# Flamingo block with a selective scan: the low halves of the shared MLP's weights made by TensorE and ScalarE instead of VectorE, in link 0

## The chip, the core and the metric

The kernel runs as one program on one core of a Trainium2 chip. The metric is the device time of one launch in microseconds (us). Its five engines are named here as the profile names them: PE (TensorE, with PEld for its weight loads), DVE (VectorE), ACT (ScalarE), POOL (GpSimd) and SP (SyncE, which in this kernel only issues transfers; SPq is its queue).

## What is computed

Four sequences ("links", `B = 4`) of 512 tokens and 512 channels pass through a gated selective scan over a context, and then through a mixture of experts with a shared MLP:

```
def step(state, xs):
    d_t, B_t, C_t, u_t = xs
    dA = jnp.exp(d_t[..., None] * A)
    state = state * dA + (d_t * u_t)[..., None] * B_t[:, None, :]
    y_t = jnp.einsum('ben,bn->be', state, C_t)
...
y = (y + D[None, :, None] * u) * jax.nn.silu(z)
x = x + jnp.tanh(g_xattn[0]) * y                       # z is the layernorm of x
...
shared = jnp.einsum('ti,hi->th', jax.nn.silu(h @ sh_gate_w.T) * (h @ sh_up_w.T), sh_down_w)
out = routed_top2_of_8_experts(h) + jax.nn.sigmoid(h @ shared_gate_w.T) * shared
x = x + jnp.tanh(g_ffn[0]) * out                       # h is the layernorm of the new x
```

The scan has 16 states for each of 512 channels. The shared MLP has 1408 hidden units, in 11 chunks of 128 (`CH = 11`).

## The kernel before

**Units.** The scan of a link runs as 32 units (`SL = 32`, counted here from 0). Unit `u` takes channel tile `e = u % 4` (128 channels on the partitions) and a pair of states `t = u // 4`. In each unit POOL multiplies the input by B (`inject`, L1680, 128x1024, into `dbu[e % 2]`), ACT makes two decays exp(delta*A) into PSUM, DVE scans them and then multiplies the states by C (`readout`, L1303, 128x1024), and PE adds the two products to the accumulator `acc` with an fp32 identity matmul each (`y_add`, L611; in units 0 to 3 also L608 for the skip term). Each step waits by semaphore for the step before; `inject(u)` waits for the scan of unit `u - 2`, since there are two `dbu` buffers, and the readout of unit `u` waits for `y_add(u - 2)` through `y_pe`.

**Two decay schemes.** Links 1 to 3 (`decays`, L976, and `scan`, L1293) use two PSUM banks, `ps[0]` and `ps[1]`: each state of the pair has its own 128x512 exponential and its own 128x512 scan, and the exponential of unit `u + 1` may begin once the scan of the same bank in unit `u` has ended. Link 0 (`decay_psum`, L963 and L964, and `scan_pair`, L1282) uses four banks, a pair for even and a pair for odd units (`da_bank0`), with one scan over 128x1024 elements; a decay of zero at the seam, written once, keeps the two states apart. It can do so since the banks `ps_gu`, which the shared MLP needs in links 1 to 3, are free in link 0.

**Weights of the MLP.** The matmuls of the shared MLP run in fp16 with each weight split in a high and a low half: high = fp16(64 w), low = fp16(64 w - high). Link 0's scan prepares them for all 11 chunks: SP loads chunk `c` as fp32 into `w32[c % 2]` (768 KB, `load_raw`, L390), ACT writes the high half to `wup` and `wdown` (`split_early`, L1029 and L1030, behind the decays of unit 3c-1), DVE writes the low half (`split_low`, L1309 and L1311, between the scan and the readout of unit 3c), and SP stores both (768 KB, `store_split`, L394 and L395) and then loads the raw chunk c+2. `split_early(c)` waits for the raw chunk and for the store of chunk c-2, which used the same buffer. Chunk 0 is done before the scan. In the same stretch SP loads B and C of the next state pair every four units (`load_bc`, L387, 1024 KB), and ACT normalises and squashes z behind the decays of units 6 to 13 (`z_row`, L912, and `squash_z`, L917). DVE multiplies z in units 14, 16, 17 and 19 (`silu_z`, L1225).

**Order.** There is no planner: each engine runs its own hand-written list in order, and an instruction whose semaphore is not there holds back all that is behind it on its engine. `extra_in` names the units in which DVE has other work between scan and readout; POOL's injection two units later then waits for that readout too. Behind link 0's scan stand its residual, norm and router with the projections of link 1 (`between(0)`), and then the scans of links 1 to 3 with the MLP beside them.

## Time and profile before

| what | value |
|---|---|
| median of 3 runs | 1186.2 us (1185.58 to 1187.29) |
| the profiled execution, its own time | 1186.63 us |
| its span, first to last instruction | 1184.8 us |
| busy over the span: PE, DVE, ACT, POOL | 1022.0, 833.8, 613.7, 513.3 us |
| granted TensorE clock, mean over the span | 0.915 of full |

Busy times are sums over stages with different limits, so a stage has to be looked at by itself. Link 0's scan runs from 45.44 us to 175.49 us of the span. In a timeline, a row gives the start, the duration, the engine, the line, the operation, the tiles written and read and how many instructions are merged; DVE instructions that follow each other overlap by some 0.1 us, so the distance between starts says what an instruction costs and not its duration. The scan rows are named TENSOR_TENSOR_SCAN. An fp32 matmul of 128x512 shows as two instructions.

### The profile page before, as it was taken

What the parts mean: (1) busy time and instruction counts of PE and PEld (TensorE: products, weight loads), DVE (VectorE), ACT (ScalarE), POOL (GpSimd) and SP (SyncE); (2) the same over time, 40 slices, a digit from 0 to 9 for tenths busy, and PEclk for the clock granted to TensorE, in tenths of its full rate; (3) what the DMA queues carried; (4) which work ended last, traced back from release to release, by engine and by line L of the source; (5) the groups of instructions that cost most, each with busy time, mean ns of one, the idle gap of its engine ahead of it and who ended that gap; (6) DMA issues with size and microseconds to landing.
All of it is one profiled execution on the core that took longest, in us unless ns stands there. A gap on an engine that the chain in (4) does not pass through costs nothing.

```text
span 1184.8 us, 14272 instructions
## 1 busy us (share of the span) xinstructions
PE 1022.0 (86%) x4608; PEld 507.2 (43%) x4609; DVE 833.8 (70%) x1112; ACT 613.7 (52%) x868; POOL 513.3 (43%) x268
## 2 busy tenths in 40 slices
PE   7456577799999999999999998888998999999960
PEld 4112122444443544444444443453445666666630
DVE  6899998889998679998679999427673222222253
ACT  4664425677765567674738766423353334334320
POOL 0376661377880347892147887111011111111255
PEclk9698878599999799999889999979998999999985
DMA  5365531353321454432335342539444222222358
GB/s 201 122 223 184 182 130 45 116 195 129 124 93 63 133 184 138 154 109 78 106 97 196 134 138 86 194 111 388 162 164 140 83 89 80 79 89 85 100 179 283
DMA packets 56512, 165.55 MB, mean 140 GB/s; under 512 B 7616, under 2 KB 8128, under 8 KB 55440
## 3 DMA queue, kind: packets, MB, share of 16 engines
q1 hardware_dynamic: 48192, 132.96, 32.5%
q0 software_dynamic: 8272, 31.99, 8.4%
q8 instruction: 25, 0.41, 0.1%
q14 instruction: 23, 0.19, 0.1%
HBM read 134.26 MB, written 36.96 MB: 145 GB/s over the span
## 4 chain that ended last, share of the span: by engine, by line
PE 61%; DVE 19%; issue 8%; ACT 6%; DMA 4%; POOL 2%; DVEq 0%; POOLq 0%; SPq 0%; ACTq 0%
PE ps_gu L670 13%; PE acc L802 12%; PE acc L611 10%; PE acc L692 8%; PE ps_gu L827 6%; DVE land L1293 5%; DVE land L1282 4%; PE ps L632 2%; DVE w L1303 2%; PE ps_gu L580 2%; DVE land L1207 2%; DVE land L1303 2%; POOL land L1754 2%; PE ps L790 2%; ACT L1018 1%
## 5 line engine op out<-in xcount | busy, mean ns | idle before, releaser
L1680 POOL TENSOR_TENSOR land<-land 128x1024 f32<-128x1024 f32 x124 | 372.2, 3008 | 211.5 <-DVE land L1267 97.2
L670 PE MATMUL ps_gu<-xh,wup 128*128 128x512 f16 x704 | 219.6, 382 | 17.4 <-ACT mbuf L1018 11.5
L1293 DVE TENSOR_TENSOR_SCAN land<-ps,land 128x512 f32<-128x512 f32 x192 | 223.4, 1203 | 0.4
L611 PE MATMUL acc<-w,ident 128*128 128x512 f32 x384 | 186.7, 609 | 8.6 <-DVE w L1303 8.6
L976 ACT ACTIVATE ps<-land,amat 128x512 f32<-128x512 f32 x192 | 129.7, 687 | 109.0 <-DVE land L1293 108.6
L802 PE MATMUL acc<-land,wup 128*128 x936 | 154.7, 316 | 0.0
L670 PE MATMUL ps_gu<-xl,wup 128*128 128x512 f16 x352 | 134.2, 381 | 0.0
L1303 DVE TENSOR_TENSOR w<-land 128x1024 f32<-128x1024 f32 x96 | 129.6, 1350 | 6.0 <-PE acc L611 4.4
L611 PE MATMUL acc<-land,ident 128*128 128x512 f32 x128 | 80.2, 765 | 61.1 <-DVE land L1303 60.9
L1739 POOL DMA_INDIRECT xst<-x_dram,listed x39 | 38.7, 993 | 200.3 <-PE ps L790 199.7
L670 PEld LDWEIGHTS ps_gu<-xh,wup 128*128 128x128 f16 x704 | 69.1, 98 | 122.8 <-issue 48.4
L611 PEld LDWEIGHTS acc<-w,ident 128*128 128x128 f32 x384 | 74.7, 196 | 80.5 <-issue 55.3
L802 PEld LDWEIGHTS acc<-land,wup 128*128 128x128 f16 x936 | 89.3, 99 | 42.0
L1507 DVE COPY wup<-ps 128x768 f16<-128x768 f16 x39 | 21.8, 558 | 106.0 <-PE ps L816 106.0
L827 PE MATMUL ps_gu<-land,wup 128*128 x351 | 82.1, 379 | 0.8 <-DVE wup L1507 0.8
L611 PEld LDWEIGHTS acc<-land,ident 128*128 128x128 f32 x128 | 26.8, 232 | 114.3 <-DVE land L1303 92.9
L1692 POOL TENSOR_TENSOR xl<-land,xh 128x512 f16<-128x512 f32 x16 | 18.7, 1197 | 127.4 <-ACT xh L996 127.4
L692 PE MATMUL acc<-wdown,land 128*128 128x512 f16 x252 | 66.9, 425 | 4.8 <-DMA wdown<-down_split 3.8
L1052 ACT ACTIVATE hhi<-mbuf 128x352 f16<-128x352 f32 x39 | 19.4, 497 | 89.5 <-DVE mbuf L1497 89.5
L1497 DVE SCALAR_TENSOR_TENSOR mbuf<-mbuf,acc 128x352 f32<-128x352 f32 x39 | 20.3, 520 | 57.7 <-PE acc L802 57.7
L670 PEld LDWEIGHTS ps_gu<-xl,wup 128*128 128x128 f16 x352 | 34.6, 98 | 48.5 <-issue 16.3
L827 PEld LDWEIGHTS ps_gu<-land,wup 128*128 128x128 f16 x351 | 34.3, 98 | 37.0 <-issue 0.9
(199 smaller groups left out, 1543.0 us busy)
## 6 DMA issues: line engine op xcount, KB each, us to landing
land<-bc_dram SPq DMA_DIRECT2D x32, 1024.0 KB, 5.4
wup<-up_split SPq DMA_DIRECT2D x44, 512.0 KB, 3.4
y_dram<-wdown SPq DMA_DIRECT2D x39, 256.0 KB, 2.0
w<-w_raw SPq DMA_DIRECT2D x11, 768.0 KB, 6.3
wdown<-down_split SPq DMA_DIRECT2D x32, 256.0 KB, 2.7
land<-x_up POOLq DMA_DIRECT2D x10, 704.0 KB, 8.1
y_dram<-w_raw SPq DMA_DIRECT2D x24, 256.0 KB, 3.7
up_split<-wup SPq DMA_DIRECT2D x11, 512.0 KB, 2.7
```

Of the source, the lines that this page charges most:

```text
L580: last = pe.matmul(ps_y[e % 2][:], win[:, k, e * P:(e + 1) * P], ctxb[:, k, :], start=(k == 0), stop=(k == KT - 1))
L611: last = pe.matmul(acc[:, e, :], ident[:], slots[:, e % 2, n, :], start=False, stop=(n == 1 and u >= SL - ET), skip_group_check=True)
L670: last = pe.matmul(bank[:], wup[:, slot, at:at + P], rhs[:, k, :], start=(n == 0), stop=(n == UPS // 2 - 1), skip_group_check=True)
L692: last = pe.matmul(acc[:, m, :], lhs[:, P * m:P * (m + 1)], down_tile(slot, low), start=(c == 0 and n == 0), stop=(c == CH - 1 and n == 2) ...
L802: last = pe.matmul(bank, xgt[:, slot, (ET * xlow + k) * P:(ET * xlow + k + 1) * P], wall[:, bass.ds(e, 1), at:at + I_MOE].rearrange("p a b ...
L827: last = pe.matmul(ps_y[slot][:], ht[:, slot, (KH * hlow + k) * P:(KH * hlow + k + 1) * P], wall[:, bass.ds(e, 1), at:at + DI].rearrange(" ...
L976: act.activation(ps[n], delta[:, e, :], ACT.Exp, scale=amat[:, e, 2 * t + n:2 * t + n + 1])\
L1282: ve.tensor_tensor_scan(st[:, e % 2, :, :].rearrange("p n l -> p (n l)"), da_bank0[e % 2].rearrange("p n l -> p (n l)"), dbu[:, e % 2, :, ...
L1293: ve.tensor_tensor_scan(st[:, e % 2, n, :], ps[n], dbu[:, e % 2, n, :], 0.0, ALU.mult, ALU.add).then_inc(s["scan_n"], 1)
L1303: ve.tensor_tensor(slots[:, e % 2, :, :], st[:, e % 2, :, :], bc[:, t % 2, 2:4, :], ALU.mult)\
L1680: pool.tensor_tensor(dbu[:, e % 2, :, :], du[:, e:e + 1, :].broadcast_to([P, 2, L]), bc[:, t % 2, 0:2, :], ALU.mult).then_inc(s["dbu_ready ...
L1739: pool.indirect_dma_start(xst[:, i % 2, :], None, x16_dram, rows(ap=listed[:, i:i + 1], axis=0))\
```

## The change

The low halves of chunks 1 to 10 are taken from DVE. PE forms raw - high/64 for a block of 512 columns in a PSUM bank of `ps_gu`: an fp32 matmul of the raw block by the identity and an fp16 matmul of the high half by `minus16`, the identity times -1/64 (`weight_low`). A chunk has three blocks, so there are 30 (`LOWS`), one in each of the units 1 to 30, ahead of `y_add(u)` on PE. ACT empties the bank into the low half, times 64, two units after the matmul (`weight_low_out(u - 3)` behind the decays of unit u). Since `ps_gu` is now in use, link 0 takes the decay scheme of the other links, with two banks, two exponentials and two scans of 512 a unit. `split_early` moves from unit 3c-1 to unit 3c-2. On SP, the load of raw chunk c+2 and then the store of chunk c stand at step 3c+2 instead of 3c (store first), on `low_ps` and `low_out`; the last store, of chunk 10, stands behind the load of link 1's x, and the loads of the first two split chunks of link 1 behind link 1's B and C. POOL waits for a readout in units 16, 18, 19 and 21 only.

```
-        return u % 3 == 0 or u in GATE_UNITS_0
+        return u in GATE_UNITS_0
...
+        minus16 = sb("minus16", [P, P], F16)
...
+        LOWS = 3 * (CH - 1)
+        def low_block(c, j):
+            i = c % 2
+            raw = w32[:, i, 512 * j:512 * (j + 1)]
+            if j < 2:
+                return raw, wup[:, i, 512 * j:512 * (j + 1)], wup[:, i, UPW + 512 * j:UPW + 512 * (j + 1)]
+            return raw, wdown[:, i, 0:DNW], wdown[:, i, DNW:2 * DNW]
...
-        da_bank0 = [ps_01[:], ps_gu[:]]
...
+            def next_raw(c):
+                after(sp, s["low_ps"], 3 * (c - 2))
+                load_raw(c)
...
-                sp.wait_ge(s["prep_lo"], c + 1)
+                if c == 0:
+                    sp.wait_ge(s["prep_lo"], 1)
+                else:
+                    sp.wait_ge(s["low_out"], 3 * c)
...
-            load_raw(2)
+            next_raw(2)
...
-                if u % 3 == 0 and 0 < u:
+                if u % 3 == 2 and 2 < u:
...
-                    store_split(c)
...
-                        load_raw(c + 2)
-            sp.wait_ge(stored[0], 32 * S_OF[0])
-            sp.wait_ge(stored[1], 32 * S_OF[1])
-            load_up(0)
-            load_up(1)
+                        next_raw(c + 2)
+                    store_split(c)
...
+            store_split(CH - 1)
...
+            sp.wait_ge(stored[0], 32 * S_OF[0])
+            sp.wait_ge(stored[1], 32 * S_OF[1])
+            load_up(0)
+            load_up(1)
...
-                        pe.wait_ge(s["scan_done"], SL)
+                        pe.wait_ge(s["low_out"], 3 * (CH - 1))
...
+            def weight_low(n):
+                c, j = 1 + n // 3, n % 3
+                raw, high, low = low_block(c, j)
+                if n == 0:
+                    pe.wait_ge(s["dtv_ok"], ET)
+                    pe.wait_ge(s["const_dve2"], 5)
+                if j == 0:
+                    pe.wait_ge(s["prep_hi"], c + 1)
+                after(pe, s["low_out"], n - 1)
+                pe.matmul(ps_y[n % 2][:], ident[:], raw, start=True, stop=False, skip_group_check=True)
+                pe.matmul(ps_y[n % 2][:], minus16[:], high, start=False, stop=True, skip_group_check=True)\
+                    .then_inc(s["low_ps"], 1)
...
+                if 1 <= u <= LOWS:
+                    weight_low(u - 1)
...
-            def decay_psum(u):
-                t, e = u // ET, u % ET
-                after(act, s["scan_done"], u - 1)
-                to = da_bank0[e % 2]
-                act.activation(to[:, 0, :], delta[:, e, :], ACT.Exp, scale=amat[:, e, 2 * t:2 * t + 1])
-                act.activation(to[:, 1, 1:L], delta[:, e, 1:L], ACT.Exp, scale=amat[:, e, 2 * t + 1:2 * t + 2])\
-                    .then_inc(s["da_ready"], 1)
...
-                    act.wait_ge(s["lg_ok"], bb)
+                    after(act, s["lg_ok"], bb)
+                    act.wait_ge(s["ids_ok"], 1)
...
-                    after(act, s["scan_n"], 2 * (SL * (bb - 1) + u - 1) + n + 1)
+                    after(act, s["scan_n"], 2 * (SL * bb + u - 1) + n + 1)
...
+            def weight_low_out(n):
+                c, j = 1 + n // 3, n % 3
+                raw, high, low = low_block(c, j)
+                act.wait_ge(s["low_ps"], n + 1)
+                act.activation(low, ps_y[n % 2][:], ACT.Copy, scale=WS).then_inc(s["low_out"], 1)
...
-                if u < ET:
-                    act.wait_ge(s["delta_ok"], u + 1)
-                if u == 0:
-                    act.wait_ge(s["da_zero"], 2)
-                decay_psum(u)
-                if u % 3 == 2 and u // 3 + 1 < CH:
+                decays(0, u)
+                if u >= 3:
+                    weight_low_out(u - 3)
+                if u % 3 == 1 and u // 3 + 1 < CH:
...
+            weight_low_out(LOWS - 1)
...
-            def scan_pair(u):
-                e = u % ET
-                ve.wait_ge(s["da_ready"], u + 1)
-                injected(0, u)
-                ve.tensor_tensor_scan(st[:, e % 2, :, :].rearrange("p n l -> p (n l)"),
-                                      da_bank0[e % 2].rearrange("p n l -> p (n l)"),
-                                      dbu[:, e % 2, :, :].rearrange("p n l -> p (n l)"),
-                                      0.0, ALU.mult, ALU.add).then_inc(s["scan_done"], 1)
...
-                ve.wait_ge(s["da_n"], 2 * (SL * (bb - 1) + u) + n + 1)
+                ve.wait_ge(s["da_n"], 2 * (SL * bb + u) + n + 1)
...
-                if bb == 0:
-                    ve.wait_ge(s["scan_done"], u + 1)
-                else:
-                    ve.wait_ge(s["scan_n"], 2 * (SL * (bb - 1) + u + 1))
+                ve.wait_ge(s["scan_n"], 2 * (SL * bb + u + 1))
...
+            ve.tensor_scalar(minus16[:], ident16[:], -1.0 / WS, None, ALU.mult).then_inc(s["const_dve2"], 1)
...
-            ve.tensor_copy(row_id[:], ps[0][:, 0:P])
-            ve.wait_ge(s["dtv_ok"], ET)
-            for n in range(2):
-                ve.memset(da_bank0[n][:, 1, 0:1], 0.0).then_inc(s["da_zero"], 1)
+            ve.tensor_copy(row_id[:], ps[0][:, 0:P]).then_inc(s["ids_ok"], 1)
...
-                scan_pair(u)
-                if u % 3 == 0 and u > 0:
-                    split_low(u // 3)
+                scan(0, u, 0)
+                scan(0, u, 1)
...
-                if bb == 0:
-                    after(pool, s["scan_done"], u - 1)
-                else:
-                    after(pool, s["scan_n"], 2 * (SL * (bb - 1) + u - 1))
+                after(pool, s["scan_n"], 2 * (SL * bb + u - 1))```

How the lists move, at three places. DVE, units 6 to 8 of link 0, before (L1282 is the scan, L1309 and L1311 the low halves, L1303 the readout):

```order
L1282 SCALAR_TENSOR_TENSOR land<-ps,land 128x1024 [waits dbu_ready,da_ready]
L1309 SCALAR_TENSOR_TENSOR wup<-w,wup 128x1024 [waits prep_hi]
L1311 SCALAR_TENSOR_TENSOR wdown<-w,wdown 128x512
L1303 TENSOR_TENSOR land<-land 128x1024 [waits y_pe,scan_done]
L1282 SCALAR_TENSOR_TENSOR land<-ps_gu,land 128x1024 [waits dbu_ready,da_ready]
L1303 TENSOR_TENSOR land<-land 128x1024 [waits y_pe,scan_done]
```

The same units after (L1315 is the scan, L1322 the readout):

```order
L1315 SCALAR_TENSOR_TENSOR land<-ps,land 128x512 [waits dbu_ready,da_n]
L1315 SCALAR_TENSOR_TENSOR land<-ps,land 128x512 [waits da_n]
L1322 TENSOR_TENSOR land<-land 128x1024 [waits y_pe,scan_n]
L1315 SCALAR_TENSOR_TENSOR land<-ps,land 128x512 [waits dbu_ready,da_n]
L1315 SCALAR_TENSOR_TENSOR land<-ps,land 128x512 [waits da_n]
L1322 TENSOR_TENSOR land<-land 128x1024 [waits y_pe,scan_n]
```

Every unit of DVE now reads scan, scan, readout. ACT, units 8 to 10, before (L963 and L964 are the decays, L1029 and L1030 the high halves, L912 and L917 the work on z):

```order
L963 ACTIVATE ps<-land,amat 128x512 [waits scan_done]
L964 ACTIVATE ps<-land,amat 128x511
L1029 ACTIVATE wup<-w 128x1024 [waits stored1,raw_in1]
L1030 ACTIVATE wdown<-w 128x512
L912 ACTIVATE land<-land,shift,rstd 128x512 [waits shift_ok]
L963 ACTIVATE ps_gu<-land,amat 128x512 [waits scan_done]
L964 ACTIVATE ps_gu<-land,amat 128x511
L912 ACTIVATE land<-land,shift,rstd 128x512 [waits shift_ok]
L963 ACTIVATE ps<-land,amat 128x512 [waits scan_done]
L964 ACTIVATE ps<-land,amat 128x511
L917 ACTIVATE land<-land 128x512 [waits z_ok]
```

Units 9 to 10 and the decays of unit 11 after (L1002 are the decays, L1063 empties a low block, L1055 and L1056 are the high halves, L951 squashes z):

```order
L1002 ACTIVATE ps<-land,amat 128x512 [waits scan_n] x2
L1063 ACTIVATE wup<-ps_gu 128x512 [waits low_ps]
L946 ACTIVATE land<-land,shift,rstd 128x512 [waits shift_ok]
L1002 ACTIVATE ps<-land,amat 128x512 [waits scan_n] x2
L1063 ACTIVATE wup<-ps_gu 128x512 [waits low_ps]
L1055 ACTIVATE wup<-w 128x1024 [waits stored0,raw_in0]
L1056 ACTIVATE wdown<-w 128x512
L951 ACTIVATE land<-land 128x512 [waits z_ok]
L1002 ACTIVATE ps<-land,amat 128x512 [waits scan_n] x2
```

Here the wait for a store and a raw chunk stands in unit 10 between the decays of units 10 and 11, and a block is emptied in each unit. SP's transfers, steps 6 to 9 before (L394 and L395 store a chunk, L390 loads a raw one, L387 loads B and C):

```order
L394 DMA up_split<-wup 128x2048 [waits prep_lo]
L395 DMA down_split<-wdown 128x1024
L390 DMA w<-w_raw 128x1536
L387 DMA land<-bc_dram 128x2x1024 [waits dbu_ready,prod_ready]
L394 DMA up_split<-wup 128x2048 [waits prep_lo]
L395 DMA down_split<-wdown 128x1024
L390 DMA w<-w_raw 128x1536
```

Steps 8 to 12 after (L411 and L412 store, L400 loads a raw chunk, L397 loads B and C):

```order
L397 DMA land<-bc_dram 128x2x1024 [waits dbu_ready,prod_ready]
L400 DMA w<-w_raw 128x1536 [waits low_ps]
L411 DMA up_split<-wup 128x2048 [waits low_out]
L412 DMA down_split<-wdown 128x1024
L400 DMA w<-w_raw 128x1536 [waits low_ps]
L411 DMA up_split<-wup 128x2048 [waits low_out]
L412 DMA down_split<-wdown 128x1024
L397 DMA land<-bc_dram 128x2x1024 [waits dbu_ready,prod_ready]
```

At step 8 a load of B and C, a raw chunk and a store now follow each other, and the store is last.

## Rows read from the trace of the kernel before

**Rows 1.** Window: stretch, length, busy PE, PEld, DVE, ACT, POOL, clock, DMA share, GB/s

```profile
45.44:175.49 130.05, 80.42 (x130) 27.45 (x130) 129.43 (x90) 59.10 (x88) 88.32 (x31) 0.83 0.45 158
```

**Rows 2.** Timeline of DVE in link 0: start us, us, engine, line, operation, tiles

```profile
45.44 2.29 DVE L1282 TENSOR_TENSOR_SCAN land<-ps,land 128x1024 f32<-128x1024 f32 x1
...
104.52 2.27 DVE L1282 TENSOR_TENSOR_SCAN land<-ps_gu,land 128x1024 f32<-128x1024 f32 x1
...
109.82 2.28 DVE L1282 TENSOR_TENSOR_SCAN land<-ps,land 128x1024 f32<-128x1024 f32 x1
...
142.94 2.28 DVE L1282 TENSOR_TENSOR_SCAN land<-ps,land 128x1024 f32<-128x1024 f32 x1
145.14 1.20 DVE L1309 SCALAR_TENSOR_TENSOR wup<-w,wup 128x1024 f16<-128x1024 f32 x1
...
154.96 2.28 DVE L1282 TENSOR_TENSOR_SCAN land<-ps_gu,land 128x1024 f32<-128x1024 f32 x1
...
175.49 0.68 DVE L1321 TENSOR_TENSOR land<-acc,land 128x512 f32<-128x512 f32 x1
```

**Rows 3.** Timeline of DVE in link 1, where the scans are split

```profile
326.94 2.33 DVE L1293 TENSOR_TENSOR_SCAN land<-ps,land 128x512 f32<-128x512 f32 x2
...
330.44 2.33 DVE L1293 TENSOR_TENSOR_SCAN land<-ps,land 128x512 f32<-128x512 f32 x2
```

**Rows 4.** Groups by form, 50 to 260 us: busy, mean ns of one, idle before

```profile
L963 ACT ACTIVATE ps<-land,amat 128x512 f32<-128x512 f32 x14 | 9.7, 692 | 30.0 <-DVE land L1282 30.0
L1029 ACT ACTIVATE wup<-w 128x1024 f16<-128x1024 f32 x10 | 10.4, 1040 | 0.0
L1030 ACT ACTIVATE wdown<-w 128x512 f16<-128x512 f32 x10 | 6.1, 613 | 0.0
L901 ACT ACTIVATE land<-ps_gu 128x512 f32<-128x512 f32 x4 | 2.4, 597 | 15.6 <-PE ps_gu L580 15.6
L917 ACT ACTIVATE land<-land 128x512 f32<-128x512 f32 x4 | 2.5, 613 | 0.0
L670 PE MATMUL ps_gu<-xh,wup 128*128 128x512 f16 x29 | 9.0, 379 | 0.0
```

**Rows 5.** Timeline of PE: fp32 matmuls at the low clock and at the full clock

```profile
49.04 3.62 PE L611 MATMUL acc<-land,ident 128*128 128x512 f32 x4 [15.03 <-DVE land L1303]
...
184.31 3.60 PE L619 MATMUL ps<-land 128*128 128x512 f32 x8
```

**Rows 6.** Windows, columns as in rows 1: the granted clock in short stretches

```profile
62.00:64.00 2.00, 1.12 (x3) 0.19 (x1) 1.97 (x2) 0.69 (x2) 2.00 (x2) 1.00 1.04 305
90.00:92.00 2.00, 2.00 (x3) 0.42 (x2) 1.97 (x2) 1.10 (x2) 1.93 (x2) 0.50 0.00 0
300.00:320.00 20.00, 17.96 (x64) 7.89 (x63) 19.93 (x19) 13.71 (x19) 17.98 (x8) 1.00 0.39 131
```

**Rows 7.** Timeline of SP's queue: issue of a store and of a B and C load

```profile
59.90 0.33 SPq L394 DMA_DIRECT2D up_split<-wup  x1
...
61.65 0.57 SPq L387 DMA_DIRECT2D land<-bc_dram  x1
```

**Rows 8.** Transfers issued from 60 to 72 us: count, KB, median us to landing

```profile
land<-bc_dram SPq DMA_DIRECT2D x1, 1024.0 KB, 7.9
...
down_split<-wdown SPq DMA_DIRECT2D x1, 256.0 KB, 3.3
```

**Rows 9.** Line L390, the raw chunks, all eleven

```profile
DMA to landing us min/median/max: 5.2/6.3/11.5
```

**Rows 10.** Timeline of POOL, injections: three without a break, and one alone

```profile
109.98 2.35 POOL L1680 TENSOR_TENSOR land<-land 128x1024 f32<-128x1024 f32 x1 [2.90 <-DVE land L1303]
...
148.15 9.09 POOL L1680 TENSOR_TENSOR land<-land 128x1024 f32<-128x1024 f32 x3 [2.93 <-DVE land L1303]
```

**Rows 11.** Line L1303, the readouts of links 1 to 3: duration min/median/max

```profile
L1303 DVE TENSOR_TENSOR w<-land x96: 1206/1225/1937, 226.7 to 736.9; 128x1024 f32<-128x1024 f32 x96
```

17 lines of the change are left out of this document (9 added, 8 removed).

## The prediction

> **What bounds the kernel now.** I read the busy shares first and then left them, since the change touches one stage. The window over link 0's scan [rows 1] is the view that decides: of 130.05 us DVE is busy 129.43, against 80.42 for PE, 59.10 for ACT and 88.32 for POOL. So VectorE is the bound of this stage, with no gaps at all, and what leaves its list shortens the stage until another engine or a transfer is late. The stage ends in the residual of link 0, which reads the accumulator on DVE [rows 2], and everything behind it (projections of link 1, router, links 1 to 3, experts) hangs on that by semaphores. I looked for a thing later on that starts by itself, such as a load with a fixed place in time, and found none: the transfers are all issued behind steps of the same chain. A gain in link 0 should therefore reach the end unchanged.
>
> **What DVE gets rid of, and what the split scan costs.** In a plain stretch, the scan at 142.94 to the scan at 154.96, three units with one low half take 12.02 us [rows 2]. The low half starts 2.20 after its scan; the rest of its unit and two plain units make up the 12.02. Links 1 to 3 already run the new scheme. There, scan, scan, readout takes 330.44 - 326.94 = 3.50 us from start to start, and the two scans together 2.33 [rows 3], against 2.28 for the scan of 1024 elements. So three new units take 3 x 3.50 = 10.50 and the gain is 1.52 us a chunk, 15.2 for the ten chunks. That is less than the durations of the two instructions suggest, as instructions overlap. Two of the ten low units are longer because of other work near them: the one from 104.52 to 109.82 takes 5.30 [rows 2] where the plain one takes 12.02 less two units of 3.48, or 5.06. For both I add 0.4. Four units with z between scan and readout gain nothing and lose perhaps 0.05 each, since there the fused scan was handed over without a wait: -0.2. Sum on DVE: **15.4 us**.
>
> Ahead of the scan DVE gets one small operation (`minus16`, 128x128) and loses two writes of one column. I cost it at nothing; were it all on the path it could not cost more than the 0.68 us that 128x512 takes [rows 2].
>
> **What ACT gets.** In a unit it makes two exponentials of 0.69 as before [rows 4], empties one bank (0.60, the price of L901, which also copies 128x512 out of PSUM) and, in each third unit, writes a high half in 1.04 + 0.61, some 1.6 overlapped. That is 2.0 us in two units and 3.6 in the third, some 2.5 on the mean, of 3.50; the idle time before L963, 30.0 us in 14 cases [rows 4], was the room for this. What matters is the order. I count from the start of the scan of unit u. The second decay of u is done 0.5 us before it (it could begin when the second scan of u - 1 ended, 1.2 before), the bank is empty at +0.1, the high half done at +1.7, a squash (0.61) at +2.3, and the first decay of u + 1, which needs the first scan of u (+1.2), has to begin by 3.50 - 0.69 = +2.8. So ACT has 1.1 us to spare in a unit with a high half, 0.5 where a squash stands behind it, and none of it shows on DVE as long as nothing that ACT waits for is late.
>
> **What PE gets.** A unit has four fp32 instructions of `y_add`, and now two more and one in fp16. At the full clock eight fp32 ones take 3.60 us, 0.45 each [rows 5]; so 6 x 0.45 + 0.38 = 3.1 us of 3.50. At the low clock four take 3.62, 0.9 each [rows 5]: 6 x 0.9 + 0.8 = 6.2 us, more than a unit. Which one holds? In link 0 the granted clock is 0.83 on the mean [rows 1], 1.00 in some stretches and 0.50, that is 1.2 of 2.4 GHz, in others [rows 6]. It is low where PE had waited some us for a readout behind a low half, and PE then works without a break until it rises: 49.04 to 52.66 at the low clock, and after that full. In link 1, 17.96 busy us of 20 go with a clock of 1.00 [rows 6]. The change removes the gaps (a unit of 3.1 in 3.50 leaves 0.4), so I expect the full clock nearly throughout, and a start in which PE is up to some 3 us behind. The readout of unit u needs `y_add(u - 2)`, which may end 5.8 us after its product is there; that hides the start. PE's term: 0.
>
> **What POOL gets.** Three injections without a break take 9.09 us, 3.0 each, one alone 2.35 [rows 10]; beside each readout they take 1.0 longer. 3.3 in 3.50 is tight but less, and `inject(u)` may take up to 4.7. Term: 0.
>
> **What SP's new order costs.** This is the step where I expect something to be given back. The high half of chunk c, in unit 3c-2, needs the store of chunk c-2, which is issued in unit 3c-4 (the last block is emptied there); before it had five units, now two, 7.0 us. For most chunks a store alone is in flight, which lands in 3.3 us [rows 8], and raw chunks are issued three units or more ahead of need. But at steps 8 and 20 (c = 4 and 8) the load of B and C, the raw chunk and the store are issued at one moment, the store last. The trace has the same four transfers in another order: from the issue at 59.90 to the landing of B and C, 61.65 + 7.9 = 69.55 [rows 7, 8], 9.65 us for 2.5 MB. So the store of chunk 2 lands some 9.7 us after the start of unit 8, where ACT wants it at 7.1: ACT is held 2.6 us in unit 10 and, behind it, the decays of unit 11. Less the room of 0.5 (a squash stands there) DVE waits 2.1. In unit 22, with room for 1.1, it waits 1.5. Sum **3.6 us**. Bounds: if the store is served beside the others it lands 3.3 us after its own issue, as in [rows 8], and nothing waits: 0. If the raw chunk is as slow as the slowest, 11.5 us [rows 9] from an issue at 0.6, it comes 5.0 late: 4.5 + 3.9 = 8.4. I take 3.6, the row with the same set of transfers. The two loads of split chunks that now stand behind link 1's B and C are first needed by its fifth unit, and hide.
>
> **Sum**, against the profiled execution's own time: 1186.63 - 15.4 + 3.6 = 1174.8. It lies 0.4 above the median of the runs, so **1174.4 us** against 1186.2.
>
> **Rivals.** (A) The transfers do not collide: 1186.2 - 15.4 = 1170.8. For it: the link moves 158 GB/s on the mean [rows 1], and queues share. Against it: the 9.65 us above. (B) The collision costs more than I say, because chunks 3 and 7, with B and C one step ahead of their raw chunk, are late as well: 8.4 and up to 2 more, 1181. (C) The change ends slower, by POOL against VectorE: POOL now works in nearly all of the units without a break, and readouts of 1.94 us occur in links 1 to 3 [rows 11] where 1.22 is usual. Were each of 32 readouts 0.7 longer, that is +22.4: 1193. It decides from 15.4 / 32 = 0.48 us a readout. Against it: 1.225 is the median of 96 readouts in links where POOL works as densely, and only those behind another two-input operation are long. (D) PE stays at the low clock: 6.2 a unit gives 198 us for the stage and 1254; the gain is gone where units of PE average 130 / 32 = 4.06 us, with nearly a third of them at that clock. A PE that is behind has no gaps, and [rows 5] shows the clock rise then. (E) The stage gets shorter but something later absorbs it, or the collisions eat all of it: within 0.2%, 1186.
>
> For (C) the Trainium skill (SBUF — State Buffer, "SBUF: two separate sides") has a rule that speaks against the change: VectorE operations with two SBUF inputs and GpSimd share a port pair as an exclusive lock, and the one that starts first holds it for the whole instruction while the other fully blocks. By that rule a readout that begins with an injection in flight would wait for its end, and rival (C) would be the outcome in every unit. The trace does not agree: in 9.09 us of unbroken injections POOL is the one that gets longer, and the units beside them take 3.50 or less.
>
> **Chances.** My forecast, with a loss of 2 to 6 us (1172.8 to 1176.8), 0.50; (A) 0.25; (B) 0.15; (C) 0.03; (D) 0.02; (E) 0.05, with 0.03 of it within 0.2% and 0.02 slower. The bound for a measurable difference is 0.2%, 2.4 us. So faster 0.90, same 0.03, slower 0.07. The range reaches from 1169.5, rival (A) with a little more gained from PE's steadier clock, to 1179.5, most of (B): it holds the three first cases except for the far end of (B).
>
> **What the changed profile would show.** DVE from its first scan to the residual: 114.7 us if nothing waits, 118 by my forecast. Units of 3.50 from scan to scan. Two gaps on DVE of 1 to 3 us before the first scan of units 11 and 23, put down to ACT, with ACT's high half there put down to the DMA `up_split` or `down_split`. PE some 85% busy in the stage at a mean clock above 0.9. Injections of 3.3 us in a row. I am wrong if DVE shows gaps in other places, if readouts take 1.4 us or more, or if the stage is shorter and the end is not.

## The result, and the profile after

| | before | after |
|---|---|---|
| median of the runs, us | 1186.48 (1185.58 to 1187.29, 4 runs) | 1174.78 (1173.86 to 1176.39, 4 runs) |
| profiled execution, us (span) | 1186.63 (1184.8) | 1176.39 (1174.6) |
| link 0: first scan to residual, us | 130.05 | 119.75 |

The ratio of after to before is 0.9903, with a 95% interval from 0.9886 to 0.992. The forecast was 1174.4 us. In the changed kernel the scan is line L1315, the readout L1322, the decays L1002, the high halves L1055 and L1056, the emptying of the low blocks L1063, the low blocks' matmuls L891 and L892, `y_add` L629, the injection L1693, and on SP's queue L397 loads B and C, L400 a raw chunk, L411 and L412 store a split chunk.

The window over link 0's scan, with the columns of [rows 1]:

```profile
47.62:167.37 119.75, 98.58 (x220) 38.96 (x220) 113.55 (x102) 76.64 (x120) 99.31 (x31) 0.94 0.48 165
```

DVE lost 15.9 us of busy time (129.43 to 113.55), and the stage lost only 10.3. DVE is therefore no longer busy without gaps. PE's busy time rose by 18.2 us and its clock from 0.83 to 0.94, ACT's rose by 17.5 and POOL's by 11.0. None of the three is near the 119.75, so the stage waits somewhere for something that is not the busy time of an engine. DVE's timeline, which answers to [rows 2], has two gaps, marked in brackets with their length and the releaser:

```profile
79.20 2.33 DVE L1315 TENSOR_TENSOR_SCAN land<-ps,land 128x512 f32<-128x512 f32 x2
...
82.71 2.33 DVE L1315 TENSOR_TENSOR_SCAN land<-ps,land 128x512 f32<-128x512 f32 x2
85.08 1.23 DVE L1322 TENSOR_TENSOR land<-land 128x1024 f32<-128x1024 f32 x1
...
89.23 2.34 DVE L1315 TENSOR_TENSOR_SCAN land<-ps,land 128x512 f32<-128x512 f32 x2 [2.93 <-ACT ps L1002]
...
135.79 2.34 DVE L1315 TENSOR_TENSOR_SCAN land<-ps,land 128x512 f32<-128x512 f32 x2 [2.34 <-ACT ps L1002]
...
167.37 1.88 DVE L1340 TENSOR_TENSOR land<-acc,land 128x512 f32<-128x512 f32 x3
```

A unit is 3.51 us (79.20 to 82.71). The scans at 89.23 and 135.79 are those of units 11 and 23. From scan to scan, each of these units takes 3.0 and 2.4 us more than the usual unit, 5.4 in sum. Without them the stage would be 114.3. ACT's timeline shows what held it ahead of each gap, the second gap in the last line:

```profile
86.53 1.06 ACT L1055 ACTIVATE wup<-w 128x1024 f16<-128x1024 f32 x1 [3.75 <-DMA down_split<-wdown]
87.49 0.61 ACT L1056 ACTIVATE wdown<-w 128x512 f16<-128x512 f32 x1
88.01 0.61 ACT L951 ACTIVATE land<-land 128x512 f32<-128x512 f32 x1
88.53 1.28 ACT L1002 ACTIVATE ps<-land,amat 128x512 f32<-128x512 f32 x2
...
133.60 1.06 ACT L1055 ACTIVATE wup<-w 128x1024 f16<-128x1024 f32 x1 [3.67 <-DMA down_split<-wdown]
```

The high half stands 3.75 us for the store of `down_split`. Behind it come a squash and the decays that DVE waits for. The store was issued last of four transfers, as SP's queue shows, and the transfers of 75.7 to 78 us give the time from each issue to its landing (they answer to [rows 7] and [rows 8]):

```profile
75.81 0.37 SPq L397 DMA_DIRECT2D land<-bc_dram  x1
76.22 0.47 SPq L400 DMA_DIRECT2D w<-w_raw  x1
76.73 0.43 SPq L411 DMA_DIRECT2D up_split<-wup  x1
77.20 0.77 SPq L412 DMA_DIRECT2D down_split<-wdown  x1
```

```profile
land<-bc_dram SPq DMA_DIRECT2D x1, 1024.0 KB, 6.4
w<-w_raw SPq DMA_DIRECT2D x1, 768.0 KB, 8.3
up_split<-wup SPq DMA_DIRECT2D x1, 512.0 KB, 8.5
down_split<-wdown SPq DMA_DIRECT2D x1, 256.0 KB, 9.2
```

They land in their order of issue, at 82.2, 84.5, 85.2 and 86.4. The last lands 10.6 us behind the first issue. The forecast took 9.65, from the same four transfers in another order.

On PE the first `y_add` comes after a long wait and at the low clock, as [rows 5] had it. Later ones, and the two parts of a low block, are at the full clock:

```profile
51.27 3.68 PE L629 MATMUL acc<-land,ident 128*128 128x512 f32 x4 [14.15 <-DVE land L1322]
...
77.65 1.02 PE L891 MATMUL ps_gu<-w,ident 128*128 128x512 f32 x2
78.51 0.38 PE L892 MATMUL ps_gu<-wup,minus 128*128 128x512 f16 x1
79.34 1.98 PE L629 MATMUL acc<-land,ident 128*128 128x512 f32 x4 [0.45 <-DVE land L1322]
```

POOL's injections, which answer to [rows 10], now stand four in a row without a break, 13.84 us in all; the fifth starts at 85.19, so they are some 3.5 us apart:

```profile
71.16 13.84 POOL L1693 TENSOR_TENSOR land<-land 128x1024 f32<-128x1024 f32 x4 [0.18 <-DVE land L1315]
```

**The rest of the span.** It fell by 10.2 us and the stage by 10.3. The other stages moved too, and cancelled: the first scan begins 2.2 later (47.62 against 45.44), while the stages behind link 0 lose 2.1 in all. Two of them, 20 to 30 us and the stage behind link 3's scan (the closing stage below), are shown here, of before and then of after; the last three columns are clock, DMA share and GB/s:

```profile
20.00:30.00 10.00, 7.56 (x13) 2.14 (x14) 7.44 (x20) 6.78 (x11) 0.00 (x0) 0.83 0.23 85
738.00:797.80 59.80, 51.42 (x223) 28.09 (x224) 18.90 (x36) 19.98 (x25) 7.03 (x7) 0.86 0.41 152
```

```profile
20.00:30.00 10.00, 7.54 (x11) 2.10 (x12) 7.61 (x17) 5.25 (x8) 0.00 (x0) 0.66 0.17 68
...
733.80:789.10 55.30, 47.50 (x223) 26.03 (x224) 18.91 (x36) 19.98 (x25) 7.02 (x7) 0.94 0.44 164
```

In the front the clock is 0.66 instead of 0.83, in the closing stage 0.94 instead of 0.86. The edit changes none of the matmuls of these two stages. A profiled span of this kernel can carry some 2 to 5 us of this kind, and the experiments below are read by the length of link 0's stage first.

### The profile page after: what moved, and what is told of

It reads as the page before. It is cut to its first block, busy times and chain, and to the rows that moved or that the text cites. A ratio compares the mean times of both kernels' runs of the same rounds, so it can differ in the third digit from the quotient of the medians.

```text
span 1174.6 us, 14500 instructions
## 1 busy us (share of the span) xinstructions
PE 1042.0 (89%) x4698; PEld 518.8 (44%) x4699; DVE 818.7 (70%) x1123; ACT 630.3 (54%) x898; POOL 522.6 (44%) x268
## 4 chain that ended last, share of the span: by engine, by line
PE 61%; DVE 17%; issue 8%; ACT 7%; DMA 5%; POOL 2%; SPq 0%; POOLq 0%; DVEq 0%; ACTq 0%
PE ps_gu L688 14%; PE acc L820 12%; DVE land L1315 9%; PE acc L629 9%; PE acc L710 8%; PE ps_gu L845 6%; PE ps L650 2%; PE ps_gu L598 2%; DVE land L1239 2%; DVE w L1322 2%; POOL land L1767 2%; DMA down_split<-wdown 2%; PE ps L808 2%; PE ps_gu L614 1%; ACT L1044 1%
## 5 line engine op out<-in xcount | busy, mean ns | idle before, releaser
L1693 POOL TENSOR_TENSOR land<-land 128x1024 f32<-128x1024 f32 x124 | 382.1, 3085 | 199.0 <-DVE land L1299 101.2
L1315 DVE TENSOR_TENSOR_SCAN land<-ps,land 128x512 f32<-128x512 f32 x256 | 298.1, 1205 | 5.8 <-ACT ps L1002 5.3
L1002 ACT ACTIVATE ps<-land,amat 128x512 f32<-128x512 f32 x256 | 173.4, 687 | 146.4 <-DVE land L1315 146.0
L629 PE MATMUL acc<-w,ident 128*128 128x512 f32 x384 | 187.1, 611 | 8.6 <-DVE w L1322 8.6
L1322 DVE TENSOR_TENSOR w<-land 128x1024 f32<-128x1024 f32 x96 | 130.2, 1357 | 6.2 <-PE acc L629 4.7
L629 PEld LDWEIGHTS acc<-w,ident 128*128 128x128 f32 x384 | 75.1, 197 | 80.9 <-issue 55.7
L1526 DVE COPY wup<-ps 128x768 f16<-128x768 f16 x39 | 21.8, 558 | 106.0 <-PE ps L834 106.0
L629 PE MATMUL acc<-land,ident 128*128 128x512 f32 x128 | 66.7, 646 | 25.2 <-DVE land L1322 25.2
L629 PEld LDWEIGHTS acc<-land,ident 128*128 128x128 f32 x128 | 24.0, 200 | 62.1 <-DVE land L1322 41.0
## 6 DMA issues: line engine op xcount, KB each, us to landing
land<-bc_dram SPq DMA_DIRECT2D x32, 1024.0 KB, 5.5
wup<-up_split SPq DMA_DIRECT2D x44, 512.0 KB, 3.4
y_dram<-wdown SPq DMA_DIRECT2D x39, 256.0 KB, 2.0
w<-w_raw SPq DMA_DIRECT2D x11, 768.0 KB, 7.1
wdown<-down_split SPq DMA_DIRECT2D x32, 256.0 KB, 2.7
y_dram<-w_raw SPq DMA_DIRECT2D x24, 256.0 KB, 3.9
up_split<-wup SPq DMA_DIRECT2D x11, 512.0 KB, 3.1
```

The source lines that it names most:

```text
L629: last = pe.matmul(acc[:, e, :], ident[:], slots[:, e % 2, n, :], start=False, stop=(n == 1 and u >= SL - ET), skip_group_check=True)
L1002: act.activation(ps[n], delta[:, e, :], ACT.Exp, scale=amat[:, e, 2 * t + n:2 * t + n + 1])\
L1315: ve.tensor_tensor_scan(st[:, e % 2, n, :], ps[n], dbu[:, e % 2, n, :], 0.0, ALU.mult, ALU.add).then_inc(s["scan_n"], 1)
L1322: ve.tensor_tensor(slots[:, e % 2, :, :], st[:, e % 2, :, :], bc[:, t % 2, 2:4, :], ALU.mult)\
L1693: pool.tensor_tensor(dbu[:, e % 2, :, :], du[:, e:e + 1, :].broadcast_to([P, 2, L]), bc[:, t % 2, 0:2, :], ALU.mult).then_inc(s["dbu_ready ...
```

## The experiments

My theory: two collisions on SP's queue hold ACT, and all else that the change does costs what the working says. The rivals were that the two gaps come from ACT's own work, that the split of the scan carries part of the gain or loss, that PE is nearly the bound, and that POOL and VectorE hold each other up. The first four of the table ran on one chip, the next four on another and the last four on a third, each time with the kernel before among them. Medians are compared within a group; between groups only lengths of stages are.

| kernel | median us (range, runs) | ratio to before | stage link 0, us | DVE waits for ACT in it, us |
|---|---|---|---|---|
| again | 1177.55 (1172.04 to 1183.42, 10) | 0.9933 [0.991, 0.9955] | 119.96 | 3.10, 2.37 |
| raw_ahead | 1172.23 (1167.78 to 1174.49, 5) | 0.9914 [0.9886, 0.9942] | 115.30 | 0.66 |
| bc_small | 1175.93 (1167.82 to 1180.55, 10) | 0.9926 [0.9898, 0.9953] | 114.68 | 0.32 |
| split_scan | 1183.41 (1178.8 to 1190.04, 10) | 0.9976 [0.9946, 1.0007] | 130.99 | none |
| store_first | 1170.73 (1) | | 114.31 | none |
| out_sooner | 1165.84 (1) | | 115.19 | 0.78 |
| pe_double | 1177.93 (1) | | 125.13 | 0.30, 2.49, 2.98 |
| raw_ahead_busy | 1170.35 (1160.83 to 1172.29, 5) | 0.9892 [0.9875, 0.9908] | 115.53 | 0.78, 0.28 |
| again5 | 1175.52 (1173.15 to 1178.71, 6) | 0.9899 [0.9869, 0.9929] | 119.63 | 2.85, 2.34 |
| store_first5 | 1169.78 (1160.96 to 1174.16, 6) | 0.984 [0.98, 0.9879] | 114.53 | 0.16 |
| best | 1165.3 (1162.34 to 1174.8, 6) | 0.9824 [0.9785, 0.9864] | 114.52 | 0.15 |
| pool_free | 1181.92 (1) | | 123.05 | 0.31 |

The kernel before had medians of 1185.02 beside the first four, 1184.15 beside the next four and 1185.63 beside the last four. The ratios are not the quotients of these medians and differ from them by up to 0.003. The stage is read from one trace of each kernel.

**again**, the changed kernel without an edit.

> The changed kernel once more, unchanged, as the measure for the others and to see which of its stages repeat. Theory: link 0's scan takes 119 to 120 us from its first scan to the residual, with two waits of DVE, 2 to 3 us each, before the scans of units 11 and 23, both from ACT behind the down_split store; total 1173 to 1177. The other stages (the front, link 2, the closing) move by 1 to 4 us with the granted TensorE clock and not with the change. Rival: the front really begins its scan 2 us later with the change (47.6 instead of 45.4) and link 2 really takes 2 us more; then both are there again.

The two gaps are there again, in the same units, and the stage is within 0.2 us of the first. They belong to the program and not to one execution. Of the rival, one part is gone and one is there: the first scan begins at 45.80 and not at 47.6, but link 2's scans, from the first start to the last end, take 140.0 us again, as in the first trace (139.9), where the kernel before had 137.7. Two traces of one kernel below, **store_first** and **store_first5**, have 137.6 and 140.0, so that stretch can move by as much with no edit at all; what moves it was not tried. The whole time varies by far more than the stage, and its median, 1177.55, lies just above the 1177 that was expected at most.

**raw_ahead**: the raw chunk is issued a step before the store, so that at steps 8 and 20 it no longer stands with the load of B and C and the store.

```diff
+                if u % 3 == 1 and 2 < u and u // 3 + 2 < CH:
+                    next_raw(u // 3 + 2)
                 if u % 3 == 2 and 2 < u:
-                    c = u // 3
-                    if c + 2 < CH:
-                        next_raw(c + 2)
-                    store_split(c)
+                    store_split(u // 3)
```

> The raw chunk c+2 is loaded at step 3c+1 instead of 3c+2, so at steps 8 and 20 the store stands behind the load of B and C alone. Theory (the store waits for what is ahead of it in the queue): up and down stores land 2 to 3 us sooner, the waits of DVE before units 11 and 23 fall from 3.0 and 2.4 to under 0.8 each, the stage takes 114.3 to 115.5 us, total 1170 to 1171, 4 to 5 us under the changed kernel. Rival (two units are too few for any store, since the block is emptied so late): the waits stay above 2 us and the total stays at 1175.

The stage falls to 115.30 and one gap of 0.66 is left. Its transfers of 73.8 to 76 us, without the 768 KB of a raw chunk between B and C and the store:

```profile
land<-bc_dram SPq DMA_DIRECT2D x1, 1024.0 KB, 6.4
up_split<-wup SPq DMA_DIRECT2D x1, 512.0 KB, 6.2
down_split<-wdown SPq DMA_DIRECT2D x1, 256.0 KB, 7.0
```

The store lands in 7.0 us instead of 9.2, as 768 KB less stand ahead of it. In unit 10 ACT still waits 1.5 us for it. The median, 1172.23, is 5.3 under **again** but 1.2 above the range that was expected.

**bc_small**: link 0's loads of B and C from the third on fill 8 partitions instead of 128, 64 KB instead of 1 MB. The other partitions keep old values, so link 0's states are not those of the reference; the instructions and their shapes are unchanged.

```diff
-                sp.dma_start(bc[:, t % 2, :, :].rearrange("p (a n) l -> p a (n l)", a=2), src).then_inc(bc_in[t % 2], 16)
+                rows = 8 if bb == 0 and t >= 2 else P
+                src = bass.AP(bc_dram.tensor, 2 * L * t, [[0, rows], [DS * L, 2], [1, 2 * L]])
+                sp.dma_start(bc[0:rows, t % 2, :, :].rearrange("p (a n) l -> p a (n l)", a=2), src).then_inc(bc_in[t % 2], 16)
```

> As the changed kernel, but the loads of B and C of link 0 from the third state pair on bring 8 partitions instead of 128 (64 KB instead of 1024 KB), so link 0's states are not the right ones. The order of the queue is the changed kernel's. Theory (the collision is one of bytes): the down store of steps 8 and 20 lands some 7.4 us after the step's first issue instead of 10.6, no wait of DVE over 0.5 us, stage 114.3 to 115, total 1170 to 1171. Rival (the raw chunk and the store alone are already too much): waits of 1.5 us or more stay, total above 1173.

The order of the queue and ACT's work are those of the changed kernel; only bytes ahead of the store were taken away, and the gaps go from 5.4 to 0.3 us, since the last store lands 6.8 us behind its own issue instead of 9.2 (8.0 behind the step's first issue, where 7.4 was expected). This excludes ACT's own work as their cause. Its median is just 1.6 us below **again**, in a range of 12.7, though the stage is 5.3 shorter: the whole time was expected at 1170 to 1171 and says little here, as the other stages vary by more than the difference.

**split_scan**: only the scan is split; the low halves are made by DVE again (`split_low` at `u % 3 == 0`), with the order of SP, ACT and POOL as before (the edit is shown in part).

```diff
-                if 1 <= u <= LOWS:
-                    weight_low(u - 1)
...
-                if u >= 3:
-                    weight_low_out(u - 3)
-                if u % 3 == 1 and u // 3 + 1 < CH:
+                if u % 3 == 2 and u // 3 + 1 < CH:
...
+                if u % 3 == 0 and u > 0:
+                    split_low(u // 3)
```

> Only the second half of the change: link 0 with two exponentials and two scans of 512 and two banks, but the low halves on DVE, and ACT's, SP's and POOL's order as in the kernel before. Theory: plain units of 3.50 instead of 3.48 us, ten longer ones unchanged, stage 130.0 to 131.0, total 1186.5 to 1187.5, the same as before within the noise. Rival: the two banks make DVE wait for ACT in the units with a high half, stage above 132 and total above 1188; or the split scan itself is a gain, below 1185.

In this kernel's timeline of DVE, three units with one low half take 157.49 - 145.37 = 12.12 us, against 12.02 in [rows 2]:

```profile
145.37 2.33 DVE L1306 TENSOR_TENSOR_SCAN land<-ps,land 128x512 f32<-128x512 f32 x2
...
147.61 1.20 DVE L1319 SCALAR_TENSOR_TENSOR wup<-w,wup 128x1024 f16<-128x1024 f32 x1
...
157.49 2.33 DVE L1306 TENSOR_TENSOR_SCAN land<-ps,land 128x512 f32<-128x512 f32 x2
```

The stage is 0.9 us longer than before, one trace against one. The split by itself costs about that much; the whole gain, and more, is the low halves'. The median doesn't show this cost: it is 1.6 under that of the kernel before, where 1186.5 to 1187.5 was expected, and the interval of the ratio holds 1. By the letter that is the rival's "below 1185"; the stage, which is what the edit touches, did not get shorter. From here to **store_first** taking the low halves from DVE, with nothing late on the queue, is worth 130.99 - 114.31 = 16.7 us.

**store_first**: at a step the store is issued first, then the raw chunk, then B and C.

```diff
+                if u % 3 == 2 and 2 < u:
+                    c = u // 3
+                    store_split(c)
+                    if c + 2 < CH:
+                        next_raw(c + 2)
                 if u % ET == 0 and ET <= u < SL - ET:
                     load_bc(0, u // ET + 1)
-                if u % 3 == 2 and 2 < u:
-                    c = u // 3
-                    if c + 2 < CH:
-                        next_raw(c + 2)
-                    store_split(c)
```

> The changed kernel with one edit in SP's order: at each step the store comes first, then the raw chunk, and the load of B and C last. Theory (each transfer waits for what is ahead of it): the stores of steps 8 and 20 land 3 to 4 us after their issue and no longer hold ACT; the raw chunk of the same step, issued some 1 to 2 us into unit 8, lands at 7.3 to 8.3 where ACT wants it at 7.1, so DVE waits 0 to 0.8 us before unit 11 and less before unit 23; stage 114.5 to 115.5 us. Rival (the order in the queue is of no account, only the sum of the bytes): a wait of 2 us or more stays, stage near 119.

No gap for ACT is left, and the stage is 114.31, where the forecast had 114.7 for a stage in which nothing waits. The four transfers at the same step (75.4 to 78 us), in the profile's order and not in that of issue:

```profile
land<-bc_dram SPq DMA_DIRECT2D x1, 1024.0 KB, 6.9
w<-w_raw SPq DMA_DIRECT2D x1, 768.0 KB, 5.1
up_split<-wup SPq DMA_DIRECT2D x1, 512.0 KB, 2.7
down_split<-wdown SPq DMA_DIRECT2D x1, 256.0 KB, 3.4
```

The same 2.5 MB go at the same moment, and the store lands in 3.4 us instead of 9.2. B and C, now last, need 6.9 instead of 6.4, and nothing waits for them. ACT's longest wait for a transfer is now 0.2 us, for a raw chunk. What cost the two gaps is the store's place in the queue, not the bytes of the step.

**out_sooner**: the low block is emptied one unit earlier, and the raw chunk and the store move a step forward with it. At steps 8 and 20 they now go ahead of the B and C load; it is steps 4 and 16 where all four stand together, but each store now has three units until ACT needs it, and not two.

```diff
-                if u % 3 == 2 and 2 < u:
+                if u % 3 == 1 and 2 < u:
...
-            store_split(CH - 1)
...
-                if u >= 3:
-                    weight_low_out(u - 3)
+                if u >= 2:
+                    weight_low_out(u - 2)
...
-            weight_low_out(LOWS - 1)
```

> ACT empties a block one unit after its matmul instead of two, so that the store of a chunk is issued at step 3c+1, before the load of B and C, and the raw chunk too. Theory: the waits before units 11 and 23 are gone (under 0.5 us), but ACT now waits for PE, which starts at the low clock and some units behind: waits of DVE of 1 to 3 us in all near units 4 to 8, none later; stage 115.5 to 118 us. Rival (PE's start is covered): no wait anywhere, stage 114.3.

Less than expected: one gap of 0.78 on DVE in unit 5. The cause is the expected one, PE behind at the low clock when the stage starts, and ACT waits for its block in units 2 to 4:

```profile
56.09 0.60 ACT L1062 ACTIVATE wup<-ps_gu 128x512 f16<-128x512 f32 x1 [1.86 <-PE ps_gu L891]
```

The wait is 1.86 us in each of the three units. Behind units 2 and 3 ACT's room hides it; behind unit 4, where a high half stands too, 0.78 us of it reach DVE in unit 5. The two units between a block's turn on PE and its emptying cover PE's late start; with one, ACT waits, and DVE only once.

**pe_double**: each low block is formed twice, on the order of **raw_ahead**.

```diff
-                pe.matmul(ps_y[n % 2][:], ident[:], raw, start=True, stop=False, skip_group_check=True)
-                pe.matmul(ps_y[n % 2][:], minus16[:], high, start=False, stop=True, skip_group_check=True)\
-                    .then_inc(s["low_ps"], 1)
+                for again in range(2):
+                    pe.matmul(ps_y[n % 2][:], ident[:], raw, start=True, stop=False, skip_group_check=True)
+                    last = pe.matmul(ps_y[n % 2][:], minus16[:], high, start=False, stop=True, skip_group_check=True)
+                last.then_inc(s["low_ps"], 1)
```

> The order of raw_ahead, with each low block formed twice on PE, the second over the first. Theory (a unit takes PE 2.8 to 3.1 us at the full clock, of 3.50): 0.43 x 2 + 0.21 more make 3.9 to 4.1 us, PE becomes the bound at the full clock, DVE waits for PE or, through the low blocks, for ACT in most units, stage 122 to 130 us. Rival (PE has more room than the forecast says): stage under 118. If PE fell to the low clock in this, the stage would be above 150.

The stage's window shows PE as the bound, at a clock of 0.97:

```profile
45.31:170.44 125.13, 119.83 (x304) 52.84 (x305) 117.75 (x101) 76.40 (x119) 97.22 (x31) 0.97 0.49 158
```

A unit of PE is now 3.86 us (100.26 to 104.12 between two `y_add` in its timeline), above DVE's 3.50. The length agrees with the theory, but not wholly by its mechanism: 5.5 us of it are two gaps in which DVE waited for ACT, and ACT for `down_split`. SP's queue shows where they come from. The raw chunk waits for the low blocks on PE, and with PE late it is issued no sooner than B and C:

```profile
76.42 0.33 SPq L400 DMA_DIRECT2D w<-w_raw  x1
76.86 1.05 SPq L397 DMA_DIRECT2D land<-bc_dram  x1
77.95 0.47 SPq L411 DMA_DIRECT2D up_split<-wup  x1
78.47 0.51 SPq L412 DMA_DIRECT2D down_split<-wdown  x1
```

So a late PE brought back the collision that **raw_ahead** had removed. The run shows that one more block a unit makes PE late; it doesn't show that the stage is PE's time and nothing else. With one block a unit, as in **store_first**, PE is busy for 96.53 us in 32 units, 3.0 each, with 0.5 to spare.

**raw_ahead_busy**: **raw_ahead** with `keep_busy(130)` for `keep_busy(60)`, idle matmuls while PE waits for the first inputs.

> The order of raw_ahead, and 130 instead of 60 idle matmuls of PE ahead of the first projection to x, to fill 4 of the 4.9 us in which PE waits there. Theory (the front begins its scan at 45.4 or 47.6 us by the granted clock alone, and a wait of 4.9 us is what lowers it): the eight matmuls of the projection take 3.5 us instead of 5.3 to 6.4, the first scan starts at 43 to 44.5 us, stage 115.3, total 2 to 3 us under raw_ahead, 1168 to 1170. Rival (the clock falls anyway, or the extra matmuls delay the projection): first scan at 45.4 us or later, total 1171 to 1173.

The first scan begins at 44.53 and the stage is 115.53. The front is 1.2 us shorter than that of **raw_ahead** (45.72). The projection takes 3.60 us, as expected; the first scan is at the late edge of what was expected, and the median, 1170.35, a little above it. Beside **raw_ahead**, on another chip, it is 1.9 lower, which is less than what single executions vary by.

**again5**, the changed kernel once more, beside the next two.

> The changed kernel once more, in the same call as the two below, to have the difference between the three from the same chip. Theory: stage 119.7 to 120.0 us with the two waits before units 11 and 23; total some 10 to 12 us under the kernel before, with single executions spread by 2 to 4 us by the granted clock of the stages that the change doesn't touch.

**store_first5**, the kernel of **store_first**, timed in more runs.

> store_first timed. Theory: it takes the 5.4 us of waits back whole, so stage 114.3 us and a median 4.5 to 6 us under the changed kernel's of this call; ratio to the kernel before 0.985 to 0.989. Rival: the gain of the stage is lost behind it (in the loads of B and C of link 1 or the first split chunks), and the total stays within 2 us of the changed kernel.

The difference to **again5**, which ran beside it, is 5.7 us in the medians, and 5.1 in the stages (119.63 to 114.53). The intervals of the two ratios overlap by 0.001, but five of its six runs lie under the lowest of **again5**. The ratio, 0.984, is a little below the 0.985 to 0.989 that was expected.

**best**: **store_first** with `keep_busy(130)`.

> store_first with 130 instead of 60 idle matmuls ahead of the projection to x. Theory: stage 114.3 us, first scan at 43.5 to 45 us where the others have 45.4 to 47.7, total 1 to 3 us under store_first of this call. Rival: the front's gain is one of the granted clock in a single execution, and the medians of both agree within 1 us.

0.9824 with an interval from 0.9785 to 0.9864: faster than the changed kernel (0.9899 [0.9869, 0.9929] beside it): the intervals just do not meet, and five of its six runs lie under the lowest of **again5**. Against **store_first5** the median is 4.5 lower, more than expected, but the intervals overlap and the time does not tell the two apart; the trace shows the first scan 1.3 us earlier (44.05 against 45.36). In its PE timeline the idle matmuls and then the x projection:

```profile
12.84 7.42 PE L869 MATMUL ps<-ones 128*128 128x128 f16 x130
...
21.30 3.60 PE L606 MATMUL ps_gu<-land 128*48 128x512 f32 x8 [0.98 <-DVE land L1252]
```

The eight instructions of the projection take 3.60 us here, 5.30 in **store_first5** and 6.40 in the first trace of the changed kernel: the first at the full clock, the last mostly at the low one, after PE had idled for 4.9 us.

**pool_free**: **store_first**, with `extra_in` never true in link 0, so that an injection no longer waits for the readout in the four units with z.

```diff
 def extra_in(bb, u):
     if bb == 0:
-        return u in GATE_UNITS_0
+        return False
```

> store_first, but POOL never waits for a readout in link 0, so that its injections also start beside the product with z in units 14, 16, 17 and 19. Theory (an injection in flight delays a two-input operation of DVE only where it starts just ahead of it): the four units get at most 0.7 us longer each, plain units stay at 3.50 with readouts of 1.23, stage 114.5 to 117 us. Rival (the lock that would have made the change slower): readouts of 1.6 us or more in most units, stage above 125.

The stage is 123.05, outside what I gave. The readouts of link 0 are 3367 ns at most, in exactly four places. DVE's timeline at one of them, and then POOL's:

```profile
97.75 0.67 DVE L1257 SCALAR_TENSOR_TENSOR land<-land 128x512 f32<-128x512 f32 x1
98.33 3.36 DVE L1322 TENSOR_TENSOR land<-land 128x1024 f32<-128x1024 f32 x1
101.62 2.32 DVE L1315 TENSOR_TENSOR_SCAN land<-ps,land 128x512 f32<-128x512 f32 x2
103.98 1.23 DVE L1322 TENSOR_TENSOR land<-land 128x1024 f32<-128x1024 f32 x1
```

```profile
97.97 2.64 POOL L1693 TENSOR_TENSOR land<-land 128x1024 f32<-128x1024 f32 x1 [0.58 <-DVE land L1315]
...
104.02 3.39 POOL L1693 TENSOR_TENSOR land<-land 128x1024 f32<-128x1024 f32 x1 [3.41 <-DVE land L1315]
```

At 97.97 the injection starts ahead of the readout (98.33), runs 2.64, nearly its own 2.35, and ends at 100.61. The readout ends at 101.69, 1.08 behind that, which is nearly its own 1.23. It stood still for 2.1 us. At 103.98 the readout starts 0.04 ahead of the injection and takes its 1.23, and it is the injection that gets 1.0 longer (3.39). So whichever starts first runs and the other stands. Four readouts at 2.13 more each are 8.5 us, and 123.05 - 114.5 = 8.55.

## Why the prediction was right, and where not

**The bound, and that the gain reaches the end.** Right in the first result: DVE had no gaps, the stage moved with its list, and from link 1's first scan to the end the trace takes 958.4 us, where before took 960.5. In **again** and **again5** this stretch is 962.8 and 962.6, in **split_scan** 956.6. So it moves by more than 2 us in both directions, and whether some 2 us of the gain are lost there is not settled with one trace of the kernel before.

**DVE gains 15.4 us.** Right: 130.05 - 114.3 = 15.7, and the unit is 3.51 where 3.50 was forecast. **split_scan** shows that the split costs 0.9, which the working had inside its chunk sum: it took the unit of links 1 to 3 for the new one, and so needed no price for the split.

**`minus16` costs nothing.** Not tried alone. The first scan began 2.2 later than before in the profile, but at 45.8 in **again** and **again5**, which have it too. The difference to 45.44 is at most 0.4.

**ACT has 1.1 or 0.5 us of room.** Right. Of waits of 3.75 and 3.67 us on ACT, 3.0 and 2.4 reached DVE, so the room was 0.7 and 1.3. In the three traces with the store first and nothing else in link 0 edited, ACT holds DVE up for 0.16 us at most; its work in that stage is 76.7 of some 114.5.

**PE is not the bound, and its late start hides.** Right in its sum: 3.0 us a unit where 3.1 was forecast, and a start at the low clock (3.68 for four). **out_sooner** shows what covers the start: the second unit between a block and its emptying.

**SP's order costs 3.6 us.** The mechanism, the units, the releasers and the transfer are as forecast. The size was not: this term was mis-sized by 1.8 us. The store landed 10.6 and not 9.65 us behind the first issue, and the gaps are 3.0 and 2.4, not 2.1 and 1.5. The row that I took had the store first and B and C last. Why the same bytes took a tenth longer with the store last was not tried; with the store first in **store_first** all four had landed 8.6 us (77.27 + 6.9 - 75.54) behind the first issue, so the time for these bytes is no constant. Once the set was 1 us later, the gaps were too, since the room on ACT was used up: that is 0.9 for each. Rival (A), no collision, fell by the gaps; rival (B) had them longer and put more of them on chunks 3 and 7, and there the trace has only a third wait of ACT for `down_split`, of 0.2 us, and none on DVE.

**The loads of split chunks that were moved behind link 1's B and C hide.** Right: up to the start of link 2's scans the only wait for a split chunk is one of 0.6 us on PE's weight load, where before had one of 0.7.

**POOL costs nothing, and the trace disagrees with the lock.** The term is right, and the reading beside it was wrong. I wrote that the trace does not agree with the exclusive lock, as POOL is the one that gets longer. It does agree, and [rows 10] could have told it: 9.09 is 2.35 and two of some 3.4, an injection that starts ahead of a readout and has all but ended when that one starts, and two that start behind one and pay 1.0. In the changed kernel's plain units the readout starts 0.04 to 0.12 us ahead of the injection (71.04 and 71.16), and POOL pays 1.0 us. In **pool_free** the injection starts first, and the readout pays 2.1. The Trainium skill (SBUF — State Buffer, "SBUF: two separate sides") says that the one that starts first holds the shared ports while the other blocks; both runs agree with it. What I should have asked is who starts first in each unit.

The other two arguments against rival (C) were wrong in the same way, and the trace of the kernel before has the rows. The low half of the 5.30 us unit, which the forecast put down to other work near it, is longer since an injection was in flight when it started, and a long readout of link 1 since POOL had started another product 0.37 us before it. First the DVE rows of both, then the POOL rows:

```profile
106.72 1.43 DVE L1309 SCALAR_TENSOR_TENSOR wup<-w,wup 128x1024 f16<-128x1024 f32 x1
...
284.64 1.89 DVE L1303 TENSOR_TENSOR w<-land 128x1024 f32<-128x1024 f32 x1
```

```profile
104.73 2.35 POOL L1680 TENSOR_TENSOR land<-land 128x1024 f32<-128x1024 f32 x1 [1.85 <-DVE land L1303]
...
284.27 1.16 POOL L1686 TENSOR_TENSOR land<-mbuf,land 128x512 f16<-128x512 f32 x1
```

The injection ends at 107.08, 0.36 us into the low half, which takes 1.43 instead of 1.20. The product ends at 285.43, 0.79 into the readout, which takes 1.89 instead of 1.23. All 22 readouts over 1.4 us in links 1 to 3 of the kernel before start while POOL is at work.

The change escapes for two reasons. An injection that starts with a readout ends 3.3 to 3.4 later, before the next readout at 3.51, which leaves 0.1 to 0.2 us. And in the four units with z, where DVE's extra work would let the injection in first, `extra_in` still makes it wait; **pool_free** shows what that wait is worth. The first reason is argued from the rows and was not tried by itself. Rival (C) had a real mechanism, and I put it aside for a wrong reason.

**The sum.** 15.4 - 3.6 = 11.8 was forecast, 10.3 came in the stage, and 11.7 in the medians of the first four runs. In the later comparisons the medians differ by 7.5 us (**again**) and 10.1 (**again5**). So that the median fell 0.4 us from the forecast is partly luck: the stage fell 1.5 less than forecast, and the medians by 1.4 more than the stage.

## What to carry to other kernels

Where several transfers are issued at one step, put first the one that an engine waits for soonest: the order alone was worth 5 us here, with no byte less. When a fused operation is moved off the bound engine, look at what else the old order had kept apart, and price the last transfer of a burst by all the bytes ahead of it. Where VectorE and GpSimd both read two tiles, look in the timeline for which of the two starts first in each unit, since in all rows here the second pays.

## What the runs showed of the hardware that was not expected

- A readout of 1.23 us took 3.36 when an injection had started 0.36 us before it.
- In one queue, 1024, 768, 512 and 256 KB landed in the order of issue, at 6.4, 8.7, 9.4 and 10.6 us behind the first. The same 768 KB of stores, issued first, had landed within 4 us.
- The front stage has not one length but several. With 60 idle matmuls the first scan begins between 45.3 and 47.7 us in twelve traces. The clock from 20 to 30 us is 0.66 where it begins at 47.22, 47.62 and (**out_sooner**) 47.65, 0.67 where it begins at 46.7, and 0.71 to 0.83 where it begins at 46.0 or sooner; **bc_small** (0.83 and 47.65) is late for another reason: its projection to x begins at 23.54, in the others at 21.1 to 21.8. With 130 idle matmuls it began at 44.05 and 44.53. A difference of 2 us in the whole time can come from this stage alone.
